# Moving the layer norm statistics of a batch one tile ahead, in an attention and FP4 feed-forward kernel

## The diff under test

From batch 3 on, `ln1_stats` of batch b is split. The sums run in slot 3 of the attention of the batch before (t % 4 = 3), behind the squares of the hidden values of that tile, and the squares run behind `x_apply`, the last work of that tile. GpSimd's `ln1` moves, for all batches in the loop, to the place right behind the last `h_times` of the tile before, ahead of `x_times` and `h_divide`.

```diff
@@ gpsimd
             for t in range(7, NT):
                 h_times(t - 1, 1)
+                if t % TILES == 0 and t // TILES + 1 < NBATCH:
+                    ln1(t // TILES + 1)
                 if t < NT - 1:
                     x_times(t + 1)
                 h_divide(t, 0)
-                if t % TILES == 0 and t // TILES + 1 < NBATCH:
-                    ln1(t // TILES + 1)
                 h_divide(t, 1)
@@ scalar
             def ln1_stats(b):
 
+                ln1_sums(b)
+                ln1_squares(b)
+
+            def ln1_sums(b):
                 w.wait_ge(x_in[b % SLOTS], 16 * (b // SLOTS + 1))
...
                 w.wait_ge(act_step, step.n)
                 e.activation(neg_mean1[:, :], sum1[:, :], ACT.Copy, scale=-1.0 / D).then_inc(*step())
+
+            def ln1_squares(b):
                 w.wait_ge(act_step, step.n)
                 for i in range(TILES):
...
             def attention_part(t, at):
                 b, s = t // TILES + 1, t % TILES
+                if s == TILES - 1 and CUT <= b + 1 < NBATCH:
+                    if at == "a4":
+                        ln1_sums(b + 1)
+                    elif at == "d soft":
+                        ln1_squares(b + 1)
                 if b >= NBATCH:
                     return
                 if (s, at) == (0, "d stats"):
-                    ln1_stats(b)
+                    if b < CUT:
+                        ln1_stats(b)
```

## The computation

```python
def _layernorm(x, axis=-1, eps=1e-05):
    m = jnp.mean(x, axis=axis, keepdims=True)
    v = jnp.var(x, axis=axis, keepdims=True)
    return (x - m) / jnp.sqrt(v + eps)
...
# x: (8, 512, 512), ctx_1024: (8, 77, 512), H, I = (512, 1408)
    kp = jnp.einsum('bsd,ed->bse', k, Wk)
    vp = jnp.einsum('bsd,ed->bse', v, Wv) + bv
    qp = jnp.einsum('bsd,ed->bse', q, Wq) + bq
    probs = jax.nn.softmax(jnp.einsum('bqd,bkd->bqk', qp, kp) * scale, axis=-1)
    ctx = jnp.einsum('bqk,bkd->bqd', probs, vp)
    return jnp.einsum('bqd,ed->bqe', ctx, Wo) + bo
...
# fp4_linear quantises both operands to FP4 in blocks of 16 and multiplies
    gate = fp4_linear(x, w_gate)
    y = fp4_linear(x, w_up)
    h = jax.nn.silu(gate) * y
    return fp4_linear(h, w_down)
...
x = x + jnp.tanh(g_xattn[0]) * _L0_xattn_ref(ctx_1024, ctx_1024, _layernorm(x, axis=-1), ...)
x = x + jnp.tanh(g_ffn[0]) * _L0_ffn_ref(_layernorm(x, axis=-1), ...)
```

## Baseline

| | |
|---|---|
| median of 3 runs | 836.1 us (836.07 to 836.8) |
| profiled execution | 836.23 us, its span 834.4 us |
| TensorE (PE) busy | 823.9 us, 99% of the span |
| VectorE (DVE) busy | 658.1 us, 79% |
| ScalarE (ACT) busy | 462.0 us, 55% |
| GpSimd (POOL) busy | 383.1 us, 46% |
| granted TensorE clock | full in all 40 slices |
| chain that ended last, by engine | PE 79%, POOL 5%, ACT 4%, issue 4%, DVE 4%, DMA 2% |

### One profiled run, no edit

The page is one execution under the profiler, slowest core; times in us unless marked ns, Lnnn a source line. Parts: engine busy times, 40 slices in busy tenths (PEclk is TensorE's granted clock), DMA queues, the critical chain, the costliest instruction groups (busy, mean ns, idle before and its releaser), DMA issues.

```text
span 834.4 us, 11687 instructions
## 1 busy us (share of the span) xinstructions
PE 823.9 (99%) x4122; PEld 419.1 (50%) x4122; DVE 658.1 (79%) x967; ACT 462.0 (55%) x936; POOL 383.1 (46%) x331
## 2 busy tenths in 40 slices
PE   9999999999999999999999999999999999999998
PEld 5556546444554445444544444444444454444445
DVE  5796799997988869786888678876887597976654
ACT  2779576547555575546655566448544756444320
POOL 2598578764433334353334433444344343444421
PEclk9999999999999999999999999999999999999999
DMA  9722516346233425521543255324533153322232
GB/s 329 273 69 76 134 29 138 66 75 169 48 72 78 119 56 109 128 60 26 110 123 66 57 110 122 74 61 85 89 81 61 39 120 70 69 56 55 55 70 72
DMA packets 188593, 77.16 MB, mean 92 GB/s; under 512 B 172163, under 2 KB 173813, under 8 KB 188535
## 3 DMA queue, kind: packets, MB, share of 16 engines
q1 hardware_dynamic: 188535, 76.42, 39.1%
HBM read 22.76 MB, written 8.39 MB: 37 GB/s over the span
## 4 chain that ended last, share of the span: by engine, by line
PE 79%; POOL 5%; ACT 4%; issue 4%; DVE 4%; DMA 2%; SPq 1%; POOLq 0%; ACTq 0%; DVEq 0%
PE banks L1910 48%; PE banks L2029 24%; POOL arena L648 4%; ACT unread L911 1%; ACT unread L904 1%; PE banks L2045 1%; SPq L475 1%; DMA xnT<-xn 1%; DMA arena<-h_parts 1%; PE banks L1904 1%; DVE arena L1409 1%; DMA arena<-in_L_ffn_w_down_dram 1%; PE banks L1963 1%; PE banks L1991 1%; PE banks L1990 1%
## 5 line engine op out<-in xcount | busy, mean ns | idle before, releaser
L1910 PE MATMUL banks<-wgu_hi,x_T 128*128 128x512 f16 (+1 forms) x1536 | 439.7, 361 | 0.0
L1910 PE MATMUL banks<-wgu_lo,x_T 128*128 128x512 f16 (+1 forms) x768 | 277.5, 361 | 0.0
L1910 PEld LDWEIGHTS banks<-wgu_hi,x_T 128*128 128x128 f16 x1536 | 150.4, 98 | 153.8 <-issue 0.5
L2029 PE MATMUL banks<-wd,arena 128*128 128x512 f16 x1023 | 226.8, 379 | 0.0
L2029 PEld LDWEIGHTS banks<-wd,arena 128*128 128x128 f16 x1023 | 99.7, 98 | 117.3
L648 POOL TENSOR_TENSOR arena<-arena,h_r 128x1024 f32<-128x1024 f32 (+1 forms) x60 | 91.9, 1533 | 109.7 <-DVE h_r L1364 109.7
L648 POOL TENSOR_TENSOR arena<-arena,h_s 128x1024 f32<-128x1024 f32 x64 | 91.3, 1426 | 93.8 <-issue 48.7
L1910 PEld LDWEIGHTS banks<-wgu_lo,x_T 128*128 128x128 f16 x768 | 75.1, 98 | 76.8 <-issue 0.7
L648 POOL TENSOR_TENSOR xwork<-xwork,x_s 128x512 f32<-128x512 f32 x32 | 37.1, 1160 | 151.1 <-DVE xwork L1411 151.1
L1409 DVE SCALAR_TENSOR_TENSOR arena<-arena 128x384 f32<-128x384 bf16 (+1 forms) x67 | 81.7, 1219 | 28.4 <-ACT arena L840 28.4
L1563 DVE SCALAR_TENSOR_TENSOR arena<-arena,scal,banks 128x512 f32<-128x512 f32 (+1 forms) x90 | 62.0, 691 | 51.7 <-PE banks L1910 35.8
(11 more groups left out here) (197 smaller groups left out, 1030.7 us busy)
## 6 DMA issues: line engine op xcount, KB each, us to landing
ring<-in_x_dram SPq DMA_DIRECT2D x8, 1024.0 KB, 5.5
out_dram<-ring SPq DMA_DIRECT2D x31, 256.0 KB, 2.3
arena<-in_L_ffn_w_down_dram SPq DMA_DIRECT2D x4, 704.0 KB, 4.8
arena<-in_L_ffn_w_gate_dram SPq DMA_DIRECT2D x5, 512.0 KB, 9.5
arena<-in_L_ffn_w_up_dram SPq DMA_DIRECT2D x5, 512.0 KB, 10.2
ring<-in_L_xattn_Wk_dram SPq DMA_DIRECT2D x4, 256.0 KB, 5.6
ring<-in_L_xattn_Wq_dram SPq DMA_DIRECT2D x4, 256.0 KB, 5.8
wd<-in_ctx_dram SPq DMA_DIRECT2D x1, 1024.0 KB
```

Of the source, the lines that this page charges most:

```text
L1910: ended = e.matmul(at, l, r, start=(i == 0), stop=(i == len(terms) - 1))
L2029: ended = e.matmul(by_k(down_ps(t)[:, :], KD), l, r, start=(k == 0 and i == 0), stop=(k == KH - 1 and i == 2))
```

## Measured

The kernel needs nearly the same time, 0.4% less.

The changed kernel took 833.26 us, the median of 6 runs (832.92 to 833.88), beside 836.7 us for the kernel before in 6 runs (836.07 to 837.7): 3.4 us less, a ratio of 0.996, 95% interval 0.9947 to 0.9972. Timed once more beside the kernel before on another occasion, it took 833.11 us against 835.82 us, a ratio of 0.9969 (0.9958 to 0.9981). So the change takes about 2.7 us off, where 1.8 us had been forecast.

A forecast was written before the change was run, and what follows sets the result against it. The prediction took TensorE to bound the kernel from batch 3 on. Losses of 1.37 and 0.53 us, together 1.90, gave 836.1 - 1.9 = 834.2 us; with 0.1 kept back it forecast 834.3 us, range 833.5 to 836.0.

The forecast's parts named there:

- TensorE bounds this part: From batch 3 on, TensorE bounds the kernel, its product order is fixed, and it stops only where an operand is missing.
- The price: Last tile of a batch: squares of the hidden remainder, and with them VectorE's scales of next x, up to 5.66 us later.
- the transfer of the next x: Issued at 299.44 us before, expected near 302.5, still ahead of its products, which begin near 306.
- The way in which it could have been slower: Tile 7's delay reaches the x transfer or a PSUM bank beyond 3 to 4 us slack; about 838 us, slower 0.11.
- the first pair of transfers of batch 3: In the tile that begins the batch, first transfer some 2 to 5 us before 307.22, more than the 1.37 us wanted.
- the size of the loss: TensorE's loss to late transposed tiles, at batch 3's first scores and in batch 6: together 1.90 us.
- the idle time at the first scores of batch 3: TensorE busy 8.63 of ten microseconds there, so 1.37 us lost to the transposed normalised tile.
- the late second pair of batch 6: Second pair of tiles of batch 6 lands late, making that batch 89.56 us against 89.03: 0.53 us more.
- quiet: A batch in TensorE's chain of 546.13 - 457.10 = 89.03 us, taken as the base for the 0.53 us loss.
- a remainder: 0.1 us kept back from the summed gain, taking the forecast from 834.2 to 834.3 us.

## Afterwards

### Why the time fell, and why the prediction fell short

The main cause is the wait of TensorE for the transposed, normalised tiles that the scores need. Before, the pair of transfers for batch 3 was issued at 307.22 us and TensorE sat idle 1.37 us; with the change it is issued at 304.20 and TensorE runs through. Between 270 and 700 us TensorE was busy for 428.29 us before and for all 430.00 after. Moving only TensorE's first score products one or two products later, with the statistics and all other queues as before, gave 1.8 of the 2.7 us; so what counts is the landing of the tiles against TensorE's place, not the shorter queues elsewhere.

Point by point:

- That TensorE bounds this part and loses time only at the scores, where a transposed tile is missing, was right. No other wait of TensorE shows in that stretch in either trace.
- The price, later squares of the hidden remainder in the last tile of a batch, was forecast to stay hidden, and it did. They ran 5.02 us later (up to 5.66 forecast). The prediction had the transfer of the next x slip from 299.44 to near 302.5 us; it slipped to 301.50, and no product waited for it. The way in which it could have been slower, a stall in tile 7 or 8 from this slip, did not occur.
- That the first pair of transfers of batch 3 would go 2 to 5 us sooner was right: 3.0 us by the two traces. The second pairs went sooner too, in batch 6 at 579.60 in place of 585.04.
- The step that failed is the size of the loss. The prediction added the idle time at the first scores of batch 3 and the late second pair of batch 6, 1.37 + 0.53 = 1.90 us, where the traces differ by 2.55 us in that part. It called a batch of 89.03 us quiet, since TensorE counted as busy all through it. It was not quiet. With the tiles there in time a batch takes 88.90 us. In each of batches 4 to 7 the first pair landed just too late before, and the first score matmul took 0.19 us of the chain in place of 0.07. That is 0.12 us four times, 0.5 us in all. For batch 3 the gap was taken as 1.37 us of idle time; its stretch fell by 1.53. The trace has a reason for most of the rest: before, the weight load of the first score matmul also came only when the wait was over, at 310.07 us with the matmul at 310.10, while after the change it stood at 307.99 with the matmul at 308.20, behind a running product.
- The Trainium skill, page "TensorE: Matmul & The Clock Gate", section "Step-by-step: what each phase is for", has the next weights load while the current matmul runs. This case's trace agrees, with a load 0.21 us ahead of its matmul after the change and 0.03 us ahead of it before.
- The prediction then kept 0.1 us back for a remainder, and there was none. Its range ended at 833.5 us, 0.24 us above the time. With the loss at its true size the sum would have been 836.1 - 2.55 = 833.55 us, just inside. The profiled runs differ by 836.23 - 833.34 = 2.89 us, of which 0.37 lie ahead of the changed part, where a load of weights happened to land sooner. So it is partly chance that the time fell outside the range, but the term was too small by 0.65 us in any case. The first set of runs of the kernel before also lay higher (836.7 us) than the sets of other occasions (835.82 and 835.92 us), which is why the first comparison shows 3.4 us and the second 2.7; what raised that set stays open. The kernel before, run against itself, gave a ratio of 1.0001 and scattered over 2.6 us.

How the gain is made up, by experiment: with the change for batch 3 alone the kernel took 833.98 us against 835.92 (1.9 us), for batches 4 to 7 alone 835.11 against 835.92 (0.8 us); whole, 833.11 against 835.82 (2.7 us). The later batches hold the 0.12 us each and a slow landing in batch 6, which cost 0.53 to 0.78 us in the two traces of the kernel before. In both traces of the whole change that pair was not slow at all. Slower pairs met others instead, one in batch 3 issued over 3.50 us in place of 2.58 and one in batch 7 over 3.24, and these cost nothing, since the tiles now had slack.

The change needs both halves. With the statistics moved on ScalarE but the root left behind the division on GpSimd, the kernel took 836.85 us against 835.82: the root came at 304.20 us in place of 293.68, ScalarE idled 5.31 us in front of the normalising, and TensorE waited 2.18 us. In the profiled run it then worked for most of 3.8 us at the lower clock. The 7 of 11 runs whose mean clock stayed full have a median of 835.93 us. So without the root's move the gain is gone, and the loss beyond that comes with the lower clock.

Why one or two pairs of transfers in a trace take longer can be told in part. In the eight traces, 10 of the 160 transfers of these pairs took over 1.7 us to issue in place of 1.25, and at each of the 10 a load of 16 KB of instructions, on a queue of its own, was under way. First the slow second pair of batch 6, from 583 to 592 us in the kernel before (GB/s in 40 slices; queue: packets, MB, share), then the quick second pair of batch 5, from 494 to 503 us:

```profile
GB/s 0 0 0 0 0 0 0 0 0 0 0 0 0 0 184 270 190 2 0 0 0 8 10 9 109 291 271 276 282 274 207 18 0 0 0 0 0 0 0 0
q8 instruction: 1, 0.02, 1.0%
```

```profile
GB/s 419 273 0 0 0 0 0 0 0 0 0 0 0 0 137 291 290 290 158 0 119 288 291 291 175 1 0 0 0 0 36 0 0 0 0 0 36 0 0 0
q14 instruction: 2, 0.02, 0.6%
```

In the slow pair the data nearly stop for 7 slices of 0.225 us, in the quick one for a single slice. The load ran from 586.25 to 587.74 us. Which pair is hit goes with the time at which it is issued. The second pair of batch 6 was slow in the five traces that issued it at 583.17 us or later, and in none of the three that issued it by 581.07; the second pair of batch 3 was slow in the three that issued it near 313.4, and in none of the five that issued it behind 317.5; the first pair of batch 7, issued between 656.9 and 658.5 in three traces, was slow in two of them. The change thus also moved a pair out of the way of one load and another into the way of the next. That the loads are the cause is read from the times alone, and no experiment tested it.

### What to carry to other kernels

An engine that counts as 99% busy can still lose time at every handover. Compare equal pieces of its chain with each other and with the same piece where the operand is surely early; the difference, here 0.12 us a batch, stands in no list of waits. When a step is moved ahead of its turn, move every link of its chain on every engine: an operand made early on one engine gained nothing while the next link kept its old place in another engine's queue. And a transfer that lands just in time is a loss waiting to happen, as slack of a few microseconds made slow landings free.

### What the runs showed of the hardware

TensorE's clock fell after a wait of 2.18 us, and did not after one of 1.37 us in the same place. With the root left behind, 4 of 11 runs had a mean granted clock of 0.998 and took 837.74 to 837.99 us; the other 7 kept the full clock and took 835.7 to 836.86 us. Only one of the 11 was profiled, one of the 4, so whether the stall was as long in the other 7 is not shown. The Trainium skill, page "TensorE: Matmul & The Clock Gate", section "What's actually happening", ties the rate, 1.2 or 2.4 GHz, to how busy the array has been of late; the windows agree, with 0.02 us of work in the 2.20 us ahead of the slow stretch.

VectorE's busy time fell by 5.5 us though it does the same work. Its first rounding step on the hidden remainder (128x384, 32 times) fell from 1052 to 772 ns each. In tile 7 of before it took 1.90 us, beside a product of GpSimd; in the same tile after it took 0.56 us, with GpSimd idle. GpSimd's own busy time rose by 11.4 us. VectorE is off the path here, and moving only TensorE's score products gave 1.8 of the 2.7 us with VectorE busy for 660.2 us, so this is not where most of the gain comes from.
